# Dispatching six of eight token tiles to expert tiles in a two-layer transformer kernel, with results sent back tile by tile

### What is the reference?

```python
def _L1_ffn_ref(x, gate_w, biases, w1, w3, w2, sw1, sw3, sw2):
    # x: (64 * 16 tokens, 128), normalised; 8 experts of hidden width 256
    shared = silu(xt @ sw1) * (xt @ sw3) @ sw2
    scores = xt @ gate_w.T
    _, idx = top_k(scores + biases, 2)
    topv, _ = top_k(scores, 2)
    p = sigmoid(topv); p = p / sum(p)
    h = silu(einsum('td,edh->eth', xt, w1)) * einsum('td,edh->eth', xt, w3)
    y = einsum('eth,ehd->etd', h, w2)
    return einsum('te,etd->td', einsum('tk,tke->te', p, one_hot(idx, 8)), y) + shared
```

### What was edited?

Six tiles instead of four are dispatched. They come in two groups, tiles 0 to 3 and then 4 and 5, each with its own choice, counting matmuls (`later_ranks`) and slot arithmetic (`later_slots`). There are now 19 expert tiles (8 and 11). The shared expert still takes both halves at 512 columns; the eight experts take only the last two token tiles, at 256 columns. Eight dense units instead of five stand ahead of the tiles, two instead of five behind them. In front of the tiles there are 12 matmuls of 512 columns whose result isn't used. A row in the slots carries two more numbers, its token's address and its first expert; from them VectorE works out where each slot's result goes (`ways_back`). GpSimd writes each tile's result there with an indirect DMA as soon as it is made, and SyncE reads them back with three plain DMAs once all are written. The sums over the six tiles and their stores come after the last dense unit.

```diff
-OVER = HC * 2 // P - 1
+NS = 6
+ROW = D + 2
+OVER = NS * 2 - 1
+LIMITS = NS - 1
...
-        U1, FIRST = len(DENSE), 5
+        U1, FIRST = len(DENSE), 8
...
+        def dense_tiles(u):
+            hf, e = DENSE[u]
+            return range(hf * HT, (hf + 1) * HT) if e == SHARED else range(NS, NT)
...
         # SyncE
             sp.wait_ge(over_rdy, 1)
-            for o in range(OVER):
+            for o in range(OVER - 4):
+                load_over(o)
-            sp.wait_ge(scattered, 16 * 2 * HT)
+            sp.wait_ge(scattered, 16 * 2 * NS)
             for i, (j0, j1) in enumerate(XS_PARTS):
                 sp.dma_start(xs_sb[:, j0:j1], xs[j0 * P:j1 * P, :].rearrange("(j p) d -> p j d", p=P)
                              ).then_inc(xs_ld[i], 16)
-            for r in range(TILES):
-                sp.wait_ge(t_ev, r + 1)
-                sp.dma_start(ys[r * P:(r + 1) * P, :], ysb[:, r % Y_BUFS]).then_inc(ys_st[r % Y_BUFS], 16)
-            sp.wait_ge(summed, HT)
-            store(0, HT)
-            sp.wait_ge(acc_two, 1)
-            store(HT, HT + 2)
+            for o in range(OVER - 4, OVER):
+                load_over(o)
+            for b in range(Y_BUFS):
+                sp.wait_ge(ys_st[b], 16 * len(range(b, TILES, Y_BUFS)))
+            for i in range(NS // 2):
+                sp.dma_start(yg[:, 2 * i:2 * i + 2],
+                             yr[4 * i * P:4 * (i + 1) * P, :].rearrange("(i p k) d -> p i k d", p=P, k=2)
+                             ).then_inc(gathered[i], 16)
             sp.wait_ge(acc_rdy, U1)
-            store(HT + 2, NT)
+            store(NS, NT)
+            for i in range(NS // 2):
+                sp.wait_ge(summed, 2 * (i + 1))
+                store(2 * i, 2 * i + 2)
...
         # GpSimd
+            def send_back(r):
+                g.wait_ge(back_rdy, part_of(r) + 1)
+                g.wait_ge(t_ev, r + 1)
+                g.indirect_dma_start(yr, bass.IndirectOffsetOnAxis(ap=back[:, r:r + 1], axis=0),
+                                     ysb[:, r % Y_BUFS], None).then_inc(ys_st[r % Y_BUFS], 16)
...
             scatter(2)
             scatter(3)
+            g.wait_ge(slot_rdy, 2)
+            for i in range(HT, NS):
+                scatter(i)
             gate_power(2, 0, 2)
-            for b in range(Y_BUFS):
-                g.wait_ge(ys_st[b], 16 * TILES // Y_BUFS)
-            for i in range(HT):
-                gather(i)
+            for r in range(TILES):
+                send_back(r)
...
         # TensorE
             for u in range(1, FIRST - 1):
+                if u == 2:
+                    later_ranks()
                 w2_products(u)
                 if u + 2 < FIRST:
                     w13_products(u + 2)
+            w2_products(FIRST - 1)
+            keep_clock(bank[2], 12)
             slots_product(0)
             slots_product(1)
-            w2_products(FIRST - 1)
             tile_w13(0)
...
         # VectorE
+            def later_slots():
+                v.wait_ge(rank_mm, 2)
...
+                step(v.tensor_tensor(place[:, 0:n], place[:, 0:n], late[:, 1, 0:n], ALU.add))
+                place_slots(slice(HT, NS))
+                step(v.tensor_tensor(ended[:], nth[:],
+                                     over_sum[:, 1:2 * E0 + 1].unsqueeze(1).broadcast_to([P, OVER, 2 * E0]), ALU.is_ge))
...
+                v.tensor_copy(over_e[:], tile_e[:, E0:TILES]).then_inc(over_rdy, 1)
...
-            biased_best(1)
+            choose(1)
             gated(2)
+            largest(1)
+            accumulate(1)
+            gated(3)
+            later_slots()
             sigmoid_gates(1)
-            for u in range(1, FIRST - 2):
+            for u in range(2, FIRST - 2):
                 accumulate(u)
                 gated(u + 2)
...
             for u in range(FIRST, U1):
-                if u == U1 - 3:
-                    collect(range(2))
                 accumulate(u)
...
+            for pair in range(NS // 2):
+                collect(pair)
```

More of the change, by code:

```diff
@@ L197, in build @@
         over_at = sb("over_at", [P, E0])
[L198 to L207, removed]
+        nth_i = sb("nth_i", [P, OVER, 2 * E0], I32)
+        nth = sb("nth", [P, OVER, 2 * E0])
+        idf = sb("idf", [P, NS, 2])
+        chosen = sb("chosen", [P, 2, NS, E0])
+        count = sb("count", [P, NS, E0])
+        over = sb("over", [P, E0, LIMITS])
+        over_n = sb("over_n", [P, 2 * E0])
+        over_sum = sb("over_sum", [P, 2 * E0 + 1])
+        over_base = sb("over_base", [P, 2, E0])
+        over_ends = sb("over_ends", [P, HT, E0])
+        late = sb("late", [P, 2, HT, E0])
         rank_s = sb("rank_s", [P, HT, E0])
@@ L210, in build @@
         places = sb("places", [P, 2, HT, E0])
-        slot = sb("slot", [P, 2, HT], U32)
-        ended = sb("ended", [P, OVER, E0])
+        slot = sb("slot", [P, 2, NS], U32)
+        ended = sb("ended", [P, OVER, 2 * E0])
+        ended_n = sb("ended_n", [P, OVER])
+        ended_b = sb("ended_b", [P, OVER])
         over_e = sb("over_e", [P, OVER], I32)
[L214 to L222, removed]
+        tile_e_i = sb("tile_e_i", [P, E0], I32)
+        tile_e = sb("tile_e", [P, TILES])
+        tags_i = sb("tags_i", [P, TILES], I32)
+        tags = sb("tags", [P, TILES, 2])
+        token_i = sb("token_i", [P, NS], I32)
+        token = sb("token", [P, NS])
+        second = sb("second", [P, TILES])
+        back = sb("back", [P, TILES], U32)
+        share = sb("share", [P, NS, 2])
+        nothing = sb("nothing", [P, ROW])
+        xs_sb = x_place[:, 0:TILES * ROW].rearrange("p (j d) -> p j d", d=ROW)
+        yg = x_place[:, TILES * ROW:TILES * ROW + 2 * NS * D].rearrange("p (i k d) -> p i k d", k=2, d=D)
+        xw = x_place[:, 8 * HC:8 * HC + NS * ROW].rearrange("p (i d) -> p i d", d=ROW)
+        over_at_x = 8 * HC + NS * ROW
+        over_w = [x_place[:, over_at_x:over_at_x + W_COLS]]
+        over_w += [att_w[:, o * W_COLS:(o + 1) * W_COLS] for o in range(5)]
+        over_w += [U[:, 0:6].rearrange("p a d -> p (a d)"), hb[:, 0:6].rearrange("p a d -> p (a d)"),
+                   pT[:].rearrange("p a n b -> p (a n b)")[:, 0:W_COLS],
+                   score_q[:].rearrange("p a n b -> p (a n b)")[:, 0:W_COLS],
+                   xn[:].rearrange("p f i d -> p (f i d)")[:, 0:W_COLS]]
         tile_sa = m0_w1[:, 0:6].rearrange("p (b a) d -> p b (a d)", a=2)
@@ L357, in build @@
         ys_st = [sem(f"ys_st{b}") for b in range(Y_BUFS)]
-        gathered = [sem(f"gathered{i}") for i in range(HT)]
+        back_rdy = sem("back_rdy")
+        xs_tag = sem("xs_tag")
+        consts_b = sem("consts_b")
+        gathered = [sem(f"gathered{i}") for i in range(NS // 2)]
         summed = sem("summed")
@@ L392, in y0, with y1, dense_cols, dense_n @@
             return bank[u % 3]
-        def y1(u, i):
-            if u == U1 - 1 and i >= 2:
-                return bank[2]
+        def y1(u):
             return bank[6 + (u % 2 if u >= 3 else 0)]
+        def dense_tiles(u):
+            hf, e = DENSE[u]
+            return range(hf * HT, (hf + 1) * HT) if e == SHARED else range(NS, NT)
+        def dense_cols(u):
+            tiles = dense_tiles(u)
+            return slice(tiles[0] * P, (tiles[-1] + 1) * P)
+        def dense_n(u):
+            return len(dense_tiles(u)) * P
+        def normal(n, ti):
+            return xw[:, ti, 0:D] if n >= 6 and ti < NS else xn[:, ti // HT, ti % HT]
         def y_tile(r):
@@ L1147, in ranks @@
                 dst = bank[5][:, 256:256 + (HT + 1) * E0]
-                pe.matmul(v3(dst[:, 0:HT * E0], E0), tri[:], count[:], start=True, stop=False, skip_group_check=True)
+                pe.matmul(v3(dst[:, 0:HT * E0], E0), tri[:], count[:, 0:HT], start=True, stop=False, skip_group_check=True)
                 pe.matmul(v3(dst[:, 0:HT * E0], E0), ones[:], iota8[:, 0:HT], start=False, stop=False,
@@ L1155, in ranks, with later_ranks @@
                 ins.then_inc(rank_mm, 1)
+            def later_ranks():
+                pe.wait_ge(count_rdy, 2)
+                pe.wait_ge(hid1_rdy, 6)
+                dst, n = bank[5][:, 256 + (HT + 1) * E0:256 + (NS + 2) * E0], NS - HT
+                pe.matmul(v3(dst[:, 0:n * E0], E0), tri[:], count[:, HT:NS], start=True, stop=False,
+                          skip_group_check=True)
+                pe.matmul(v3(dst[:, 0:n * E0], E0), ones[:], iota8[:, 0:n], start=False, stop=False,
+                          skip_group_check=True)
+                for i in range(NS):
+                    g0 = max(i - HT + 1, 0)
+                    ins = pe.matmul(v3(dst[:, g0 * E0:(n + 1) * E0], E0), ones[:],
+                                    count[:, i:i + 1].broadcast_to([P, n + 1 - g0, E0]),
+                                    start=False, stop=i == NS - 1, skip_group_check=True)
+                ins.then_inc(rank_mm, 1)
             def slots_product(r):
@@ L1200, in w13_products @@
                     if u == FIRST:
[L1201 to L1205, removed]
```

(140 more changed lines are left out.)

75 lines of the change are left out of this document (35 added, 40 removed).

### What did one profiled run look like?

How to read it: one execution, slowest core, us unless ns; L and a number is a source line. 1 busy time by engine, 2 the same in 40 slices (tenths; PEclk the granted TensorE clock), 3 DMA queues, 4 the chain that set the end, 5 groups by cost and what they waited for, 6 DMA issues and landing times. The chain is left out here.

```text
span 195.4 us, 4119 instructions
## 1 busy us (share of the span) xinstructions
PE 182.1 (93%) x1352; PEld 159.6 (82%) x1352; DVE 139.2 (71%) x505; ACT 101.3 (52%) x312; POOL 100.7 (52%) x127
## 2 busy tenths in 40 slices
PE   7699979999998799999899999999999999899994
PEld 6598778898887578666779798888899999888883
DVE  0287878699979998879799756888755344355784
ACT  2001989688789697976764661232233444232220
POOL 6219999892847576439999620248820000037500
PEclk9999999999999999999999999999999999999999
DMA  6979999500000000000000000019851111201203
GB/s 208 417 218 363 385 372 399 182 0 0 3 2 0 2 0 3 0 0 5 0 0 3 0 3 0 0 30 343 295 175 36 43 54 43 56 21 46 59 0 107
DMA packets 11797, 18.92 MB, mean 97 GB/s; under 512 B 976, under 2 KB 7904, under 8 KB 11648
## 3 DMA queue, kind: packets, MB, share of 16 engines
q1 hardware_dynamic: 11184, 17.54, 25.7%
q0 software_dynamic: 512, 1.05, 1.7%
q10 hardware_dynamic: 80, 0.07, 0.1%
HBM read 15.64 MB, written 3.01 MB: 95 GB/s over the span
## 5 line engine op out<-in xcount | busy, mean ns | idle before, releaser
L822 ACT ACTIVATE gru<-bank 128x512 f32<-128x512 f32 x20 | 12.0, 598 | 30.0 <-PE bank L861 30.0
L585 POOL TENSOR_TENSOR h<-h,x_all 128x512 f32<-128x512 f32 x15 | 19.2, 1280 | 11.7 <-DVE x_all L1454 7.9
L632 POOL DMA_INDIRECT x_all<-ys,slot x8 | 7.7, 965 | 33.4 <-DMA ys<-w2c 31.2
L509 POOL TENSOR_TENSOR rstd<-ve,expo 128x4 f32<-128x4 f32 x8 | 8.2, 1019 | 25.4 <-DVE ve L1279 25.1
L1220 PEld LDWEIGHTS bank<-m_w,gru 128*128 128x128 f32 x160 | 19.0, 192 | 0.8 <-issue 0.2
L1220 PE MATMUL bank<-m_w,gru 128*128 128x128 f32 x160 | 19.4, 275 | 0.0
L1554 DVE TENSOR_TENSOR gru<-gru,bank 128x512 f32<-128x512 f32 x20 | 13.5, 685 | 8.0 <-PE bank L861 5.2
L746 ACT ACTIVATE sqy<-bank 128x128 f32<-128x128 f32 x64 | 16.7, 279 | 4.6 <-PE bank L981 4.6
L1454 DVE SCALAR_TENSOR_TENSOR x_all<-bank,coef,m_gamma 128x128 f32<-128x128 f32 x64 | 18.0, 344 | 0.6
L981 PEld LDWEIGHTS bank<-w2c,x_all 128*128 128x128 f32 x128 | 16.8, 191 | 1.0
L981 PE MATMUL bank<-w2c,x_all 128*128 128x128 f32 x128 | 16.8, 274 | 0.0
(11 more groups left out here) (270 smaller groups left out, 512.0 us busy)
## 6 DMA issues: line engine op xcount, KB each, us to landing
m_w<-in_m_w SPq DMA_DIRECT2D x1, 3456.0 KB, 17.9
x_all<-in_x SPq DMA_DIRECT2D x2, 768.0 KB, 6.0
x_all<-in_m_w SPq DMA_DIRECT2D x4, 384.0 KB, 4.9
x_all<-in_x SPq DMA_DIRECT2D x1, 1152.0 KB, 7.1
att_w<-in_m_w SPq DMA_DIRECT2D x3, 384.0 KB, 5.3
m_w<-in_m_w SPq DMA_DIRECT2D x2, 512.0 KB, 5.5
xs<-nothing SPq DMA_DIRECT2D x1, 960.0 KB, 20.2
ys<-w2c SPq DMA_DIRECT2D x15, 64.0 KB, 1.5
```

Source lines behind the costliest of these rows:

```text
L585: g.tensor_tensor(half(h, hf), half(h, hf), uu[:, u % 2], ALU.add).then_inc(added, 1)
L822: act.activation(sa[:, q % 3], bank[q % 3][:], ACT.Silu).then_inc(silu_rdy, 1)
```

### How fast was the old version?

| what | value |
|---|---|
| median of 3 runs | 197.5 us (196.99 to 198.11) |
| the profiled execution's own time | 197.13 us |
| its span in the profile | 195.4 us |
| TensorE matmul (PE) busy | 182.1 us, 93% |
| weight load (PEld) busy | 159.6 us, 82% |
| VectorE (DVE) busy | 139.2 us, 71% |
| ScalarE (ACT) busy | 101.3 us, 52% |
| GpSimd (POOL) busy | 100.7 us, 52% |
| granted TensorE clock over the span | 1.0 |

### What happened to the run time?

The kernel now needs 2.5% more time.

| | before | changed |
|---|---|---|
| median | 197.44 us | 202.42 us (201.48 to 203.15) |
| ratio | | 1.0247, 95% interval 1.0192 to 1.0302 |
| span in the profile | 195.4 us | 200.3 us |
| last matmul ends | 192.5 us | 190.7 us |
| first slot transpose starts | 145.2 us | 157.9 us |

The kernel became slower by 5.0 us. TensorE's last matmul ends 1.7 us earlier than before, so most of what the narrower dense units saved was used up ahead of that point. Behind it the kernel takes 6.6 us longer. The end of TensorE before the change stands in this row of its timeline (start us, length us, instruction): 32 passes of the last two dense units, from 188.73 to 192.46 us.

A forecast was written before the change was run, and what follows sets the result against it. TensorE was taken to bound the last stage. Tiles start near 157 us, 19 end near 186.5, and the tail brings the span to about 198, some 2.5 us above before: 199.5 us, between 193 and 204.

The forecast's parts named there:

- TensorE's own work: TensorE, last stage: narrower dense units remove 18 us; four more tiles, unused matmuls and second counting add; falls some 7.5 us.
- A half-width dense unit: TensorE, dense units at half the columns: 2.3 us each, with 0.12 us a matmul, against 4.5 us at full width.
- An expert tile: TensorE, expert tiles: about 1.55 us each, from 15 tiles between 145.2 and 168.4 us; four more add 6 us.
- The wait for the gate weights: Fourth dense unit's w2 products wait for VectorE's second slot arithmetic (4.6 us) and gate arithmetic (2.4 us); TensorE stands about 5 us.
- The tiles were to start near 157 us: Front of the expert tiles on TensorE: start near 157 us instead of 145, 19 tiles ending near 186.5.
- The stretch behind the last tile: Kernel's end, without dense cover: indirect write, reading back, twelve weighted sums and a store, about 11.5 us where 4.7 us stood.
- The way to the other side: Front: gate-weight wait short or overlapping unused matmuls and slot wait; tiles start near 151 us, time about 193.5; faster: 0.32.
- the wait for the slots: In front of the expert tiles: might fall together with the gate-weight wait and the unused matmuls; no size given.

### Why was the prediction right, and where its terms were off?

The prediction said slower, because TensorE's smaller work would be taken back by a new wait in front of the expert tiles and by an uncovered return behind them: 199.5 us, between 193 and 204. Measured were 202.4 us against 197.4 before. Both mechanisms were right; the loss was put at 2 us and came out as 5.0.

The two profiles differ so: TensorE's own work fell by about 7.5 us, a new wait gave back 4.3 us and slow matmuls behind it 1.5 us, so the last matmul ends 1.7 us earlier; behind it 9.6 us stand instead of 2.9, which is 6.6 us more. Together that is 4.9 us.

The main cause is the uncovered return. Before the change, five dense units stood behind the expert tiles, so writing back, gathering and summing lay beside matmuls: the last sum ended at 189.6 us and the last matmul at 192.5. With two half-width units there, the matmuls end at 190.7 us, 3.6 us after the last tile's result, and the reading back, the sums and the stores stand alone. With the reading back and the sums left out the changed kernel took 195.7 us, 6.7 us less: more than the whole loss of 5.0 us. That dense units put back behind the tiles would cover the return again was not tried.

The second cause is the front, which used up most of what the narrower matmuls saved. The gate weights stood behind the second slot arithmetic on VectorE, and TensorE waited 4.33 us for them. With the 12 unused matmuls moved into this wait and the slots loaded ahead of the expert weights, the kernel took 197.6 us, 4.8 us less, with ratio 1.001 to before. With the slot arithmetic left out and the gate weights and slot loads first, it took 196.8 us. Putting the gate weights ahead of the whole slot arithmetic, with nothing left out, was not tried. With the unused matmuls moved, the slots loaded first and the return left out it took 191.4 us, 6.3 us below the kernel before as measured beside it (197.7 us): the gains of front and return add, so the two lie one behind the other.

Point by point:

- A half-width dense unit, estimated at 2.3 us, took 2.3 to 2.4: 1.5 us for the twelve products and 0.8 to 0.9 for the products with w2. An expert tile was put at 1.55 us, from a stretch that also holds one dense unit's w2 products; tile followed tile at 1.45 us in both kernels.
- TensorE's own work was to fall by 7.5 us, and it fell by about that. The prediction read the end of the matmuls before the change as 190.7 us, with 4.7 us behind it; that is where the last unit but one ends. The last unit's sixteen passes run on to 192.5 us, 2.9 us before the end. The changed kernel's last matmul ends at 190.7 us, 1.7 us earlier, with 5.8 us of waiting and slow matmuls ahead of it that weren't there before: 7.5 us together. The forecast time doesn't use the misread number, as it adds the return to the end of the tiles.
- The wait for the gate weights was put at about 5 us. It was 4.33 us, and the slow matmuls behind it, which the sum left out, add 1.5 us (1.2 in the twelve products and 0.3 in the w2 products). The granted clock was 1.00 up to the wait and 0.50 between 146 and 148 us behind it. The Trainium skill, "TensorE: Matmul & The Clock Gate", Part 1, names two states of the clock, 1.2 and 2.4 GHz; this trace agrees, with 0.50 and 1.00.
- The tiles were to start near 157 us; they started at 157.9. That this is so near is partly luck: the wait was 0.7 us shorter than forecast and the slow matmuls, put at nothing, took 1.5 us.
- The stretch behind the last tile was put at 11.5 us. From the last result at 187.1 us to the end it took 13.2: 4.2 for the write (of which 2.0 before GpSimd, still issuing the others, came to it), 3.1 for the read, 3.6 for the sums, 2.3 for the store. This is the term that was mis-sized most, by 1.7 us: its parts were 3.5, 2.4, 3.5 and 1.9 us (11.3 in sum), and the write was counted as if GpSimd were free, the read and the store as if they landed sooner. With the last tile's result 0.6 us later than forecast it makes up the 2.3 us by which the span came out above the forecast 198.
- The way to the other side, a start near 151 us and 193.5 us, did not happen. The slots' landing at about 155 us would have stopped it: with the unused matmuls moved alone, TensorE was ready at 153.8 us, waited 1.6 us for the slots, and the kernel took 200.2 us. The prediction named the wait for the slots but put no time on it. This second limit was 2.5 us below the first and so cost nothing in the changed kernel.

### What carries over to other kernels?

Work that is dispatched has a return path, and that path needs other work to lie beside: when a change removes matmuls, look first at which of them covered something. A chain of small VectorE steps put in front of a value that TensorE needs costs about its length less the work that TensorE has ready (here 6.6 us less 2.6, and 4.3 us were measured), and here 1.5 us of slow matmuls behind the wait as well. Taking one wait away brings only the distance to the next limit, here the loads of the slots. When a gain fails to show, take the suspected waits away singly and together; if the gains add, they lie on one path.

### What did the runs show of the hardware?

The clock fell behind some short waits and not behind others. After 4.33 us of standing the granted clock was 0.50, and 256-column matmuls came 0.21 us apart instead of 0.12. After a stand of 2.18 us in the run without the slot arithmetic it was 0.50 as well. The first row is a window of the changed kernel, the others are of the run without the slot arithmetic (us, length, then busy time of each engine, granted clock, DMA share, GB/s):

```profile
146.00:148.00 2.00, 2.00 (x11) 2.00 (x11) 1.03 (x3) 0.38 (x1) 1.98 (x2) 0.50 1.11 334
```

```profile
154.00:156.00 2.00, 1.47 (x7) 1.23 (x8) 0.32 (x2) 0.45 (x2) 0.00 (x0) 0.71 1.04 295
156.00:158.00 2.00, 2.00 (x11) 2.00 (x11) 0.50 (x2) 0.55 (x2) 0.00 (x0) 0.50 1.08 387
```

With the unused matmuls moved, two stands of 1.66 and 1.62 us left it at 1.00 in the profiled execution. The four executions of that kernel differ by 2.7 us, and time and granted clock over the span go together: 198.75 us at 0.987 and 199.54 (the profiled one) at 0.988, 200.82 at 0.978 and 201.40 at 0.979. Where the clock fell in the two longer ones isn't recorded. Whether the unused matmuls are needed at all was not tried.

Loads whose expert number SyncE reads from memory followed each other about 1.14 us apart: seven of them kept SyncE busy from 143.3 to 150.5 us, ahead of the first slot load. With none ahead this load still went only at 148.5 us, when the row writes had landed, so the seven held it by 2.1 us. They also ran beside the last row writes: the last one landed about 2.3 us after its start without them (146.1 to 148.5 us), and 4.6 us after it in the run without the slot arithmetic (145.7 to 150.3 us), where SyncE was through with the seven loads and waited 2.5 us for it. The same slot load landed 4.4 us after its issue behind the seven and 2.6 us after it with none ahead. The Trainium skill, "DMA: Bandwidth & Descriptors", section "Queues, rings and completion order", says that descriptors are consumed in ring order on each DMA engine; these two landings agree. They don't show that the order is the cause: the row writes of GpSimd, which the profile lists under another queue (q0, against q1 for SyncE's loads), were late beside the loads too.
